# Joining products by quarters, one square on VectorE, and the last pair's outputs split by summand

### What does this kernel compute?

```python
# block 0
x = gelu(ln2d(conv1x1(inp, p1_w, p1_b)))
x_cnn, attn_in = split(x, 2)                     # convolutions, channel attention ...
x_cnn = sigmoid(conv1x1(gelu(conv1x1(attn, si_w1)), si_w2)) * conv1x1(x_cnn, pc_w)
x = gelu(conv1x1(concatenate([x_cnn, attn]), cat_w, cat_b))   # the joining products
y = x + inp
x = conv1x1(ln2d(y, n2_g, n2_b), f1_w, f1_b)     # the second norm
x1, x2 = split(x, 2)
x = conv1x1(x1 * x2, f2_w, f2_b) + y
# block 1: the image in four flips (directions 0 to 3), each token normalised, gated, scanned
for d in range(4):
    yd = (dt * sum(B * C) + xc * D) * silu(z)    # held as two summands
    o[d] = ((yd - mean(yd)) * rsqrt(var(yd) + eps)) @ out_w
x = mean of the four o[d], flipped back, + x     # then norm, GELU layer, residual
```

### What does the change do?

Three edits. The joining products are made of products of 32x64 weights, for the attention half on all 288 columns and for the convolution half on 144 columns each as `cm_ready` comes. The first half of the second norm's square is made by VectorE (a copy from PSUM, then a product), the second stays on ScalarE. In block 1, pair 1's outputs are made in two runs, `yb` ahead of direction 3's second centring and `dt` behind it, and pair 0's outputs come after them, ahead of the last variance. Banks are renumbered to suit.

```diff
-        VARL_BANKS, OUT_BANKS = ((2, 3), (4, 5)), ((6, 7), (2, 3))
+        VARL_BANKS, OUT_BANKS = ((2, 3), (4, 5)), ((2, 3), (6, 7))
...
-        CEN2_BANKS, VAR2_BANKS, HID_BANKS, W2_BANKS = (6, 7), (5, 4), ((0, 1, 2, 3), (4, 5, 6, 7)), (0, 1)
+        CEN2_BANKS, VAR2_BANKS, HID_BANKS, W2_BANKS = (2, 3), (0, 1), ((4, 5, 6, 7), (0, 1, 2, 3)), (4, 5)
...
-            def joined(c, weights, data, start):
-
-                return mm(bank(CAT_BANKS[c]), weights[:, P * c:P * (c + 1)], data[:], start=start, stop=not start)
+            def joined(weights, data, q, start, stop):
+
+                for a in range(2):
+                    for c in range(2):
+                        rows, first = Q4[2 * a + c], P * c + 2 * C * a
+                        last = mm(bank(CAT_BANKS[c], HALF, part_rows(a))[:, q], weights[rows, first:first + 2 * C], data[rows, q],
+                                  start=start, stop=stop)
+                        if stop and a == 1:
+                            last.then_inc(cat_ready, 1)
 
             pe.wait_ge(mix_ready, 2)
-            for c in range(2):
-                joined(c, w_mix[:, P:], vs, True)
-            pe.wait_ge(cm_ready, 2)
-            for c in range(2):
-                joined(c, part("cat_cnn"), cm, False).then_inc(cat_ready, 1)
+            joined(w_mix[:, P:], vs, slice(0, HALF), True, False)
+            for n in range(2):
+                pe.wait_ge(cm_ready, n + 1)
+                joined(part("cat_cnn"), cm, COLS[n], False, n == 1)
...
             pe.wait_ge(v_ready, 3)
+            centre(2, yb, stop=False)
             pe.wait_ge(u_ready, 3)
-            centre(2, yb, stop=False)
             centre(2, dt, start=False)
             pe.wait_ge(v_ready, DIRS)
-            output_of(0)
+            by_pixel(1, OUT_BANKS[1], w_out, yb, False, stop=False)
             for kind in range(KINDS):
                 pe.wait_ge(u_ready, DIRS + kind)
                 centre(3, dt, (kind,), start=False)
+            by_pixel(1, OUT_BANKS[1], w_out, dt, False, start=False).then_inc(out_in, 1)
             pe.wait_ge(rsL_ready, 1)
-            output_of(1)
+            by_pixel(0, OUT_BANKS[0], w_out, yb, False).then_inc(out_in, 1)
             pe.wait_ge(sqL_ready, 5)
             variance_of(1)
...
-            for c in range(2):
-                act.wait_ge(cen_ready, 2 * LN_N2 + c + 1)
-                fn(half(sq, c), bank(CEN2D_BANKS[c]), ACT.Square).then_inc(sq_ready, 1)
+            act.wait_ge(cen_ready, 2 * LN_N2 + 2)
+            fn(half(sq, 1), bank(CEN2D_BANKS[1]), ACT.Square).then_inc(sq_ready, 1)
...
+            dve.wait_ge(cen_ready, 2 * LN_N2 + 1)
+            v.tensor_copy(half(xn, 0), bank(CEN2D_BANKS[0])).then_inc(copied0, 1)
+            dve.wait_ge(copied0, 1)
+            v.tensor_tensor(half(sq, 0), bank(CEN2D_BANKS[0]), half(xn, 0), ALU.mult).then_inc(sq0_ready, 1)
...
             def directions(n, have, cols=slice(0, HALF)):
-                dve.wait_ge(out_in, n + 1)
+                dve.wait_ge(out_in, 2 - n)
                 dve.wait_ge(rsL_ready, have)
```

More of the change, by code:

```diff
@@ L276, in build @@
             "h_ready", "w2_in", "fin_ready"])
+        copied0, sq0_ready = sem("copied0"), sem("sq0_ready")
         block = ctx.enter_context(nc.Block())
@@ L299, in variance @@
             def variance(k, c):
-                pe.wait_ge(sq_ready, 2 * k + c + 1)
+                if k == LN_N2 and c == 0:
+                    pe.wait_ge(sq0_ready, 1)
+                else:
+                    pe.wait_ge(sq_ready, (0, 1, 3)[k] + c + 1)
                 mm(bank(VAR_BANKS[c]), mean32[:], half(sq, c), start=True, stop=True).then_inc(var_ready, 1)
@@ L562, in _, with by_pixel @@
             centre(3, yb, stop=False)
-            def by_pixel(g, banks, weights, summands, crossed, signal):
+            def by_pixel(g, banks, weights, data, crossed, start=True, stop=True):
                 for kind in range(KINDS):
@@ L572, in by_pixel @@
                             at = h ^ kind if crossed else h
[L573 to L580, removed]
+                            src = grid(data[part_rows(at), d, kind])
+                            if FLIP_H[d]:
+                                src = src[:, ::-1]
+                            if FLIP_W[d]:
+                                src = src[:, :, ::-1]
+                            last = mm(bank(b, HALF, Q4[r]), weights[part_rows(at), at], src, start=start, stop=stop)
+                return last
             def variance_of(g):
-                by_pixel(g, VARL_BANKS[g], m64, (sqs,), True, varL_in)
-            def output_of(g):
-                by_pixel(g, OUT_BANKS[g], w_out, (yb, dt) if g else (yb,), False, out_in)
+                by_pixel(g, VARL_BANKS[g], m64, sqs, True).then_inc(varL_in, 1)
             pe.wait_ge(sqL_ready, 2)
@@ L614, in _ @@
                 mm(quarter(bank(VAR2_BANKS[c]), c), mean32[:], quarter(sq2, c), start=True, stop=True).then_inc(var2_in, 1)
-            keep_warm(WARM[6], 3)
+            keep_warm(WARM[6], 6)
             pe.wait_ge(w1g_ready, 1)
```

### What did one profiled run look like?

The page is one execution under the profiler, slowest core; times in us unless marked ns, Lnnn a source line. Parts: engine busy times, 40 slices in busy tenths (PEclk is TensorE's granted clock), DMA queues, the critical chain, the costliest instruction groups (busy, mean ns, idle before and its releaser), DMA issues.

```text
span 76.0 us, 1773 instructions; the slowest of 8 cores (74.1 to 76.0 us)
## 1 busy us (share of the span) xinstructions
PE 66.4 (87%) x746; PEld 40.4 (53%) x746; DVE 37.2 (49%) x100; ACT 44.9 (59%) x77; POOL 6.8 (9%) x16
## 2 busy tenths in 40 slices
PE   4997999999698967998999999999898899979640
PEld 4864589555296734754667256434333332668410
DVE  4500045926559340450996200660998995655130
ACT  6000699048695396447783743644979897346940
POOL 7100940750000000000000000000000000000000
PEclk9999999999999999999999999999999999999999
DMA  0979989100000000000000000000000000000002
GB/s 10 100 221 290 318 269 327 62 0 0 0 0 0 13 0 0 0 0 0 0 0 4 0 9 0 0 9 0 0 0 0 0 0 9 0 0 0 9 0 78
DMA packets 1256, 3.28 MB, mean 43 GB/s; under 512 B 272, under 2 KB 528, under 8 KB 1248
## 3 DMA queue, kind: packets, MB, share of 16 engines
q1 hardware_dynamic: 1248, 3.16, 15.0%
HBM read 3.02 MB, written 0.15 MB: 42 GB/s over the span
## 4 chain that ended last, share of the span: by engine, by line
PE 63%; ACT 16%; DVE 7%; DMA 7%; issue 3%; ACTq 1%; SPq 0%; DVEq 0%
PE ps L488 7%; DMA pack_x_sb<-pack_x 7%; PE ps L341 5%; PE ps L479 5%; PE ps L579 4%; PE ps L297 4%; PE ps L518 3%; PE ps L442 3%; PE ps L301 3%; PE ps L503 3%; ACT dt L732 3%; PE ps L497 2%; PE ps L395 2%; PE ps L326 2%; PE ps L469 2%
## 5 line engine op out<-in xcount | busy, mean ns | idle before, releaser
L297 PE MATMUL ps<-idle 128*128 128x128 f32 x50 | 8.2, 311 | 1.0 <-DVE idle L792 1.0
L297 PEld LDWEIGHTS ps<-idle 128*128 128x128 f32 x50 | 7.5, 219 | 1.5 <-DVE idle L792 1.0
L488 PE MATMUL ps<-x_tok,pack_d_sb 64*64 64x288 f32 x96 | 7.0, 412 | 0.1
L341 PE MATMUL ps<-xa,pack_q_sb 128*32 128x288 f32 x48 | 6.4, 406 | 0.0
L341 PE MATMUL ps<-xb,pack_q_sb 128*32 128x288 f32 x48 | 6.4, 407 | 0.0
L950 DVE SCALAR_TENSOR_TENSOR yb<-xc,pack_c_sb,zs 128x576 f32<-128x576 f32 x4 | 3.2, 813 | 5.9 <-ACT xc L724 5.9
L488 PEld LDWEIGHTS ps<-x_tok,pack_d_sb 64*64 64x64 f32 x96 | 3.2, 132 | 3.5 <-issue 2.2
L724 ACT ACTIVATE xc<-ps,pack_c_sb 128x576 f32<-128x576 f32 x4 | 3.0, 742 | 3.3 <-PE ps L488 3.3
L301 PE MATMUL ps<-sq,mean 128*128 128x288 f32 x12 | 3.8, 427 | 0.8 <-ACT sq L700 0.6
L649 ACT ACTIVATE sq<-ps 128x288 f32<-128x288 f32 x2 | 0.8, 412 | 5.8 <-PE ps L317 5.8
L732 ACT ACTIVATE dt<-ps,pack_c_sb 128x576 f32<-128x576 f32 x4 | 2.7, 738 | 2.5 <-PE ps L503 2.5
(11 more groups left out here) (194 smaller groups left out, 139.2 us busy)
## 6 DMA issues: line engine op xcount, KB each, us to landing
pack_r_sb<-pack_r SPq DMA_DIRECT2D x1, 966.5 KB, 9.3
pack_d_sb<-pack_d SPq DMA_DIRECT2D x1, 544.0 KB, 10.6
pack_q_sb<-pack_q SPq DMA_DIRECT2D x1, 408.0 KB, 6.5
pack_c_sb<-pack_c SPq DMA_DIRECT2D x1, 373.5 KB, 11.1
pack_b_sb<-pack_b SPq DMA_DIRECT2D x1, 330.0 KB, 5.9
pack_x_sb<-pack_x SPq DMA_DIRECT2D x1, 288.0 KB, 5.2
out<-fin SPq DMA_DIRECT2D x2, 72.0 KB, 1.6
pack_a_sb<-pack_a SPq DMA_DIRECT2D x1, 34.5 KB, 1.8
```

The source lines that it names most:

```text
L297: mm(ps[:, b, 0:P], idle[:], idle[:], start=True, stop=True)
L341: last = mm(bank(CONV_BANK[g], HALF, slice(C * t, C * (t + 1))), weights[:, k, a], (xb if a else xa)[:, HH * c + k:HH * (c + 1) + k, 0:G], ...
L488: last = mm(bank(2 * SLOT[d] + kind, HALF, part_rows(h)), w_conv[rows, k, block], window(d, k)[rows], start=(begins and k == 0), stop=(k = ...
```

### How fast was the old version?

| what | value |
|---|---|
| time, median of 3 runs | 77.45 us (77.33 to 77.48) |
| the profiled execution's own time | 77.76 us |
| its span, slowest core | 76.0 us (all cores 74.1 to 76.0) |
| TensorE busy | 66.4 us, 87% |
| ScalarE busy | 44.9 us, 59% |
| VectorE busy | 37.2 us, 49% |
| chain that ended last, by engine | TensorE 63%, ScalarE 16%, VectorE 7%, DMA 7% |

### What was expected?

One core's end was taken as set by a chain alternating between TensorE, ScalarE and VectorE with little slack; +0.6 us (outputs) less 0.25 us (joining, norm) gave about +0.35 us: 77.80 us, range 77.45 to 78.15.

### What happened to the run time?

The edit cost 1.6% of the run time.

The changed kernel took 78.75 us (median of 4 executions, 78.24 to 80.88) beside 77.39 us before, 1.36 us more; the ratio is 1.0163, 95% interval 1.0129 to 1.0196. Run again unaltered in a later session, it took 77.75 us beside 77.49 us, a ratio of 1.0050 (1.0029 to 1.0072). The two intervals do not meet, and why they do not is most of what follows.

The account below looks back on a forecast made before the run.

Parts of the forecast that it names:

- Moving pair 0's outputs behind pair 1's: Block 1's tail: VectorE's first product waits for the moved outputs, so the second pair's product starts near 67.8, about 0.6 us added.
- Joining by quarters: Joining products: quarters side by side on half the columns should let GELU start 0.15 to 0.3 us earlier.
- VectorE's half of the square: Second norm: VectorE's copy and product end about when ScalarE's first square would have, 0 to 0.1 us won.
- The sum, +0.35 us: Whole kernel: +0.6 us for the tail less 0.25 us for joining and norm together, each edit counted only on the chain.

### Why was the prediction wrong?

The change adds about 0.4 us to every core and, in some executions, drops one core's TensorE to half its clock for a few microseconds; that fall is the main cause of the measured 1.36 us. In the profiled execution the core that fell took 76.9 us and the next slowest 75.8, so 1.1 us hang on it. The same kernel, run again in 6 executions without a fall, took 77.75 us, a ratio of 1.0050 or 0.39 us. Of the 1.36 us, that leaves about 1.0 us (1.36 − 0.39, an estimate across two sessions) for the falls.

- *Moving pair 0's outputs behind pair 1's puts VectorE's first product and two additions on the chain, 0.6 us.* Right, and by the way that was forecast. The last variance kept its place, 4.07 us behind that of pair 0; from pair 0's variance to the centring of the outputs it took 6.86 instead of 6.17 us on every core looked at, 0.69 us, of which 0.60 is left one product later. With this edit alone the kernel took 0.76% more, 0.59 us.
- *Joining by quarters brings GELU 0.15 to 0.3 us forward.* Right: from the last gate product to y's centring the stage shrank from 3.46 to 3.22 us.
- *VectorE's half of the square wins 0 to 0.1 us.* Wrong, and small: it costs. With the quarters alone TensorE went from y's centring to the variance in 1.71 us, with VectorE's square in 1.88 us. VectorE's copy and product, 0.46 us each, start when y is centred, and by the time they are through, ScalarE, whose table load moves forward with GELU, would have been done. The estimate set them against the old place of the table load; even against that, 1.80 us, they lose 0.08 us, and the load's earlier end makes the other 0.09.
- *The sum, +0.35 us, by terms on the chain alone.* This is the step that failed. It said that each edit counts only by what it does to the chain, and so took products at the speed that they had before; it had no term for the clock. Without a fall the sum is nearly right, 0.39 us. But an edit that shortens TensorE's work ahead of a wait lengthens its idle time: around the centring of y 0.60 and 0.57 us became 1.10 and 0.65 us, and after that the granted clock of one core went from 1.00 to 0.50; from y's centring to the next layer it took 5.59 us there instead of 3.90 in a core that kept its clock. The range ended at 78.15 us; the slowest of eight cores sets the time, so one fall is enough.

That it is the idle stretch, and not the small quarters or the new program, rests on counts of executions in which one or two cores had a mean clock under 0.98. With three idle products in the stretch, and nothing else changed, no execution of 10 had such a fall; with the quarters and VectorE's square alone, in the same session on the same chip, 4 of 10 had one. The changed kernel itself had 3 in 4 and later, on another chip, 0 in 6. The kernel before, with its large products, fell in 6 of 10 executions when three additions on VectorE held y back by enough to make TensorE idle 1.70 us, and in 0 of 6 when idle products filled that time, again in one session. Kernels that idled 1.17 us or less there had one such execution in 101 (and one with a whole die low). One fall was traced; that the others came at the same place is argued, from mean clocks that are alike (0.971 to 0.978) and from these counts. Whether the sum of the idle stretches or the longer one matters was not shown.

The Trainium skill, page "TensorE: Matmul & The Clock Gate", section "Part 1: The HAM clock gate", says that the gate of the array's clock has two levels, full and half, set by how busy the array has recently been, and that the same kernel meets it differently from run to run. This case's trace agrees on the levels (1.00 and 0.50 by the microsecond), and its counts on the rest: 6 of 10 falls with the stretch idle and 0 of 6 with it filled, and for one unaltered kernel 3 in the first 4 executions and 0 in the next 6. The same page of the Trainium skill, in section "Why this matters for your kernels", asks to avoid long idle gaps between bursts of products; here the clock fell although no gap of the 20 us ahead of the fall was longer than 1.10 us.

What stays open: why one core falls and its neighbour, with the same idle stretches, does not. In the traced execution the core that fell was 0.59 us ahead of the one shown beside it, and its clock had been the first of the eight to rise (4.42 us into its span by the trace's record, 4.77 to 7.48 us in the others); no run tests whether that matters. Nor is it known why the repeat had no falls; its chip differs from that of the kernels with falls on chip 5, and chip and session were not told apart. Of the first four executions one took 78.24 us without a fall, and in the one of 80.88 us the core with the low clock ended 3.2 us behind the next, more than the 1.69 us of the traced fall; neither was traced.

### What carries over to other kernels?

Moving work to a later place on one engine cost nothing there and cost another engine its slack: look at what the consumer does with its idle time, here VectorE's 1.24 us ahead of the last pair's product, before moving its input. When an edit makes TensorE faster ahead of a wait, look at the idle stretches that it leaves there and at the granted clock behind them, by the microsecond and on every core, and try to fill them with idle products that end before the data comes: three were enough here, and every later stage in the timeline started as it did without them. And measure such a kernel in more than one session and on more than one chip, since falls came in 3 executions of 4 and then in none of 6.

### What did the runs show that was not expected?

A clock fall needed no long pause: the kernels with two stretches of 1.10 and 0.65 us had one in 7 of 20 executions, each time on one core of the eight; with one stretch of 1.70 us it was two cores in three of the six. Not every late core had fallen: in a traced execution of 78.77 us the late core had waited 0.66 us for its input, its first variance took 2.01 us instead of 1.21, and from 25 us on it was as quick as the others, all of this under a granted clock that read 1.00 (its record began at 10.47 us). An addition of 0.46 us on VectorE ahead of y cost nothing (ratio 0.9998), because ScalarE's table load of 1.28 us ends later than the centring of y's first half. Four 32x64 products on 288 columns, side by side, took 0.71 us where two full 128x128 products took 1.13 us, from first start to last end.
